# The recurrence's square root computed as exp of half the logarithm, in the table set of the exponentials

## The chip, the cores and the metric

The kernel runs on all 8 cores of one Trainium2 chip. Each core computes two of the 16 sequences, with no exchange between cores. The metric is the device time of the slowest core in microseconds; of several runs the median counts. One execution was also recorded by the hardware profiler, and the rows below are of its slowest core, core 1.

## The reference, cut to what matters

A block with residuals in three parts: half a local-attention network (two layers, `_L0_ffn_ref`), a gated recurrence (`_L0_attn_ref`), and the same network again.

```python
x = x + 0.5 * ffn(layernorm(x))        # two layers of windowed attention and GELU
x = x + recurrence(layernorm(x))
x = x + 0.5 * ffn(layernorm(x))
```

The recurrence, in which the change lies:

```python
gate_x = sigmoid(block_diag(x, ig_w, ig_b))
gate_a = sigmoid(block_diag(x, ag_w, ag_b))
log_a = -8.0 * gate_a * softplus(a_param)
a = exp(log_a)
multiplier = sqrt(clip(1.0 - exp(2.0 * log_a), 1e-07))
normed_x = x * gate_x * multiplier
p = cumprod(a); p_prefix = clip(shift(p), 1e-07)
h = p_prefix * cumsum(normed_x / p_prefix)
```

## The kernel before, in words

A core holds its two sequences of 512 tokens as four tiles of 128 tokens. A **unit** is one sequence's tile in one layer (32 units, numbered n); a **pair** is one tile of both sequences (16 pairs). The first call of the network is pairs 0 to 7, the second is pairs 8 to 15. Between them, each of the four tiles goes through the recurrence once, and these four rounds are woven into the last tiles of the first call and the first tiles of the second. "Round 0" to "round 3" below are the four rounds, one for each tile.

There is no scheduler. Each engine has a table written out by hand (`PE_AT`, `ACT_AT`, `POOL_AT`, `DVE_AT`) which gives each stage of each unit or pair its place in that engine's own order, and an engine does its stages strictly in that order. Between engines there are only counting semaphores. So a stage that waits holds up all that stands behind it on its engine.

ScalarE's functions lie in table sets. The program's `tables(name)` (line 695 is where its load is recorded) issues a table load only if the set named isn't the one loaded last. Three sets are in use: LOG_EXP (natural logarithm and exponential), GELU_TANH and SQRT. Copies, squares and scaled copies issue no load.

A round of the recurrence is, on the engines:

- `x_norm` (VectorE, L1151) writes xn; `x_T` (TensorE) turns it; `copy_x` (ScalarE) writes R_n; `gates` (TensorE, L664).
- `gate_tanh` (ScalarE, L790, set GELU_TANH) writes R_gate, the two tanh halves of the sigmoids.
- `decays` (ScalarE, L799, LOG_EXP) writes exp(2 log a) into R_m.
- `one_less` (VectorE, L1167) makes min(R_m - 1, -1e-7) of R_m in place and raises dv_m.
- `multiplier` (ScalarE, L804, SQRT) calls for its set, waits for dv_m and writes sqrt(-0.25 R_m) into R_m, raising ac_m. This is the operation that changes.
- `sums_of_gate` and `floor` (VectorE, L1145 and L1178), then `prefixes` (ScalarE, L810 and L812, LOG_EXP) writing R_rec and R_pc.
- `gated_x` (VectorE, L1184), then `weigh` (GpSimd, L937), which waits for ac_m and multiplies R_gx by R_m; `weigh_2` (L1190), `sums` (scan R_S, L1145) and `state` (R_h, L1200) on VectorE; `back` on TensorE turns R_h, and `x2` adds it to x.

`multiplier` stands at places 163, 177, 194 and 205 of ScalarE's order. Behind it stand, in round 0, `copy_q` of unit 15 and `mid_norm` (the next stage with a set is a GELU); in round 1, `copy_y0`, `hi` and `copy_x` (next set GELU_TANH); in round 2, `copy_k`, `values` and then `norms` of unit 17 (LOG_EXP); in round 3, at once `exps_0` of unit 16 (LOG_EXP).

Other stages that the prediction follows: `norms` (ScalarE, L716, L719, L721: logarithm, exponential and square over 16 columns), which waits for GpSimd's `clamp` (L888) and which GpSimd's `refine` (L892 to L897) waits for; `rotate` (L884) and `norm_k` (L903) and `less` (L910) on GpSimd; `rope_q` and `rope_k` (L984), `square_sums` (L991) and `row_least` (L1002) on VectorE.

Of the kernel before, what the change touches and what calls it, by code (L numbers as in the profile page):

```python
# [10 lines left out]
ACT = mybir.ActivationFunctionType  # L11
# [171 lines left out]
    return int((digits[j] if isinstance(digits, tuple) else digits)[n])  # L183


LOG_EXP, GELU_TANH, SQRT = "natural_log_exp_and_others", "gelu_and_others", "sqrt_and_others"

QK_SCALE = 8.0
EPS = 1e-5
# [102 lines left out]
def build(nc, x_in, wqkv_in, wo_in, w1_in, w2_in, gate_in, small_in, consts, out):  # L292
    with ExitStack() as ctx:
        def sb(name, shape, dt=F32):
            return ctx.enter_context(nc.sbuf_tensor(name, shape, dt))

        def sem(name):
            return ctx.enter_context(nc.semaphore(name))
# [67 lines left out]
        R_m = sb("R_m", [P, WIDE])  # L366
# [42 lines left out]
        ac_qT, ac_kT, ac_P, ac_OT = sem("ac_qT"), sem("ac_kT"), sem("ac_P"), sem("ac_OT")  # L409
        ac_nb, ac_mT, ac_gl = sem("ac_nb"), sem("ac_mT"), sem("ac_gl")  # L410
        ac_xT, ac_gate, ac_a, ac_m = sem("ac_xT"), sem("ac_gate"), sem("ac_a"), sem("ac_m")
        ac_pc, ac_y0 = sem("ac_pc"), sem("ac_y0")

        po_add, po_k, po_S, po_lo = sem("po_add"), sem("po_k"), sem("po_S"), sem("po_lo")
        po_ve, po_rs, po_nb = sem("po_ve"), sem("po_rs"), sem("po_nb")
# [270 lines left out]
        def _(act):  # L686
            act_once = Once(act)
# [5 lines left out]
            def tables(name):  # L693
                if loaded[0] != name:
                    act.preload_act_table_set(name)  # L695
                    loaded[0] = name
# [102 lines left out]
                act.activation(R_m[:], R_gate[:, 1, :], ACT.Exp, scale=decay[:, 1:2], bias=decay[:, 1:2]).then_inc(ac_a, 1)  # L799

            def multiplier(p):
                tables(SQRT)
                act_once.wait_ge(dv_m, p.ended + 1)
                act.activation(R_m[:], R_m[:], ACT.Sqrt, scale=-0.25).then_inc(ac_m, 1)  # L804

            def prefixes(p):
                tables(LOG_EXP)
# [35 lines left out]
            def exp_of_a(p):  # L843
# [8 lines left out]
                          copy_out=copy_out, exps_0=lambda u: exps(u, 0), exps_1=lambda u: exps(u, 1),  # L852
                          mid_norm=mid_norm, copy_norm=copy_norm, gelu=gelu, copy_x=copy_x, gate_tanh=gate_tanh,
                          decays=decays, multiplier=multiplier, prefixes=prefixes, copy_y0=copy_y0, round_wq=lambda p: round_part(0),
                          round_wk=lambda p: round_part(1), round_wv=lambda p: round_part(2), round_next=round_next,
                          half_bias=half_bias, exp_of_a=exp_of_a, gain_of_w1=gain_of_w1)
# [415 lines left out]
```

## Time and profile before

| | us |
|---|---|
| median of 3 runs | 372.97 (372.39 to 373.15) |
| the profiled execution | 371.33 |
| its span on the slowest core | 369.5 (the cores: 368.8 to 369.5) |
| TensorE busy | 335.8 (91% of the span) |
| VectorE busy | 317.0 (86%) |
| ScalarE busy | 268.5 (73%), 553 instructions |
| GpSimd busy | 264.4 (72%) |

Busy shares are means over the whole span. The profiled execution is 1.64 us below the median of the runs, and its own span is 1.83 us shorter than its time, which is what lies around the first and last instruction. Times inside the trace are us from the span's start. Line numbers are those of the kernel before. In a row of the timeline the columns are start, length, engine, line, operation, output<-inputs, and in brackets the idle time just before it with what ended it.

### The profile page before, as it was taken

What the parts mean: (1) busy time and instruction counts of PE and PEld (TensorE: products, weight loads), DVE (VectorE), ACT (ScalarE), POOL (GpSimd) and SP (SyncE); (2) the same over time, 40 slices, a digit from 0 to 9 for tenths busy, and PEclk for the clock granted to TensorE, in tenths of its full rate; (3) what the DMA queues carried; (4) which work ended last, traced back from release to release, by engine and by line L of the source; (5) the groups of instructions that cost most, each with busy time, mean ns of one, the idle gap of its engine ahead of it and who ended that gap; (6) DMA issues with size and microseconds to landing.
All of it is one profiled execution on the core that took longest, in us unless ns stands there. A gap on an engine that the chain in (4) does not pass through costs nothing.

```text
span 369.5 us, 9919 instructions; the slowest of 8 cores (368.8 to 369.5 us)
## 1 busy us (share of the span) xinstructions
PE 335.8 (91%) x3544; PEld 274.4 (74%) x3544; DVE 317.0 (86%) x1059; ACT 268.5 (73%) x553; POOL 264.4 (72%) x414
## 2 busy tenths in 40 slices
PE   0678999999999999998888778999999999999996
PEld 0457778888888888786665556788888788888874
DVE  3989799978888977988989999998978899987554
ACT  3477586978876877688889985797856996793651
POOL 4689999957977875835347886889766798886220
PEclk9989999999999999999998999999999999999999
DMA  6953100002001101000010210200010211110001
GB/s 158 311 158 85 31 19 3 14 4 58 17 17 31 30 16 32 17 2 1 2 29 0 62 31 0 60 17 11 6 33 2 56 32 32 33 28 3 17 0 43
DMA packets 8865, 13.84 MB, mean 37 GB/s; under 512 B 1264, under 2 KB 3952, under 8 KB 8816
## 3 DMA queue, kind: packets, MB, share of 16 engines
q1 hardware_dynamic: 8816, 13.21, 14.2%
q8 instruction: 28, 0.46, 0.5%
q14 instruction: 21, 0.17, 0.2%
HBM read 5.23 MB, written 0.52 MB: 16 GB/s over the span
## 4 chain that ended last, share of the span: by engine, by line
PE 62%; DVE 14%; POOL 12%; ACT 5%; issue 5%; DMA 1%; SPq 0%; DVEq 0%; POOLq 0%; ACTq 0%
PE banks L530 16%; PE banks L615 11%; PE banks L579 7%; PE banks L595 6%; PE banks L556 5%; PE banks L631 5%; PE banks L506 4%; POOL rot L884 4%; PE banks L508 3%; PE banks L507 3%; POOL S L910 2%; DVE S L1002 2%; DVE ss L991 1%; ACT L695 1%; DMA small<-in_small 1%
## 5 line engine op out<-in xcount | busy, mean ns | idle before, releaser
L884 POOL TENSOR_TENSOR rot<-rot,rsin 128x512 f32<-128x512 f32 x64 | 82.2, 1290 | 6.1 <-DVE rsin L984 6.1
L1002 DVE CUSTOM_DVE_ANT_0 S<-banks,cst,rn 128x128 f32<-128x128 f32 x256 | 72.6, 345 | 9.3 <-PE banks L557 8.7
L910 POOL TENSOR_TENSOR S<-S,mn 128x512 f32<-128x512 f32 x64 | 66.7, 1047 | 15.0 <-DVE mn L1002 14.7
L746 ACT ACTIVATE PT<-banks 128x512 f32<-128x512 f32 x64 | 37.4, 598 | 16.5 <-PE banks L530 16.2
L506 PE MATMUL banks<-wqkv_hi,hT 128*128 128x512 f32 x96 | 45.0, 469 | 4.3 <-POOL hT_lo L877 3.2
L710 ACT ACTIVATE sq<-banks 128x512 f32<-128x512 f32 x64 | 36.4, 598 | 17.2 <-PE banks L508 10.4
L695 ACT ACT_TABLE_LOAD x36 | 46.2, 1283 | 3.5 <-POOL Va L872 2.9
L984 DVE TENSOR_TENSOR rot<-banks,rope 128x512 f32<-128x512 f32 x64 | 43.6, 681 | 4.2 <-ACT sq L710 3.8
L615 PE MATMUL banks<-mT,w 128*128 128x256 f32 (+1 forms) x192 | 44.6, 382 | 0.7 <-ACT mT L689 0.7
L984 DVE TENSOR_TENSOR rsin<-banks,rope 128x512 f32<-128x512 f32 x64 | 43.5, 680 | 0.0
L530 PE MATMUL banks<-cst,rot 128*128 128x128 f32 x256 | 39.3, 281 | 3.2 <-POOL rot L884 1.8
L530 PE MATMUL banks<-cst,S 128*128 128x128 f32 x256 | 38.2, 276 | 4.0 <-POOL S L910 2.6
L508 PE MATMUL banks<-wqkv_lo,hT 128*128 128x512 f32 x96 | 39.3, 409 | 0.0
L507 PE MATMUL banks<-wqkv_hi,hT_lo 128*128 128x512 f32 x96 | 39.0, 406 | 0.0
L615 PEld LDWEIGHTS banks<-mT,w 128*128 128x128 f32 (+1 forms) x192 | 33.0, 178 | 7.9 <-ACT mT L689 1.2
L991 DVE TENSOR_REDUCE ss<-sq 128x16 f32<-128x1024 f32 x32 | 38.6, 1207 | 0.0
L579 PEld LDWEIGHTS banks<-Va,PT 128*64 128x64 f32 x512 | 32.2, 137 | 8.2 <-issue 6.2
L579 PE MATMUL banks<-Va,PT 128*64 128x65 f32 x512 | 36.4, 224 | 1.7 <-DVE rsin L984 0.8
L530 PEld LDWEIGHTS banks<-cst,rot 128*128 128x128 f32 x256 | 30.0, 144 | 9.4 <-POOL rot L884 2.7
L579 PE MATMUL banks<-Vb,PT 128*64 128x65 f32 x512 | 36.5, 224 | 0.0
L530 PEld LDWEIGHTS banks<-cst,S 128*128 128x128 f32 x256 | 29.1, 140 | 9.5 <-POOL S L910 4.4
L556 PE MATMUL banks<-KT,QT 64*64 64x128 f32 x512 | 35.1, 276 | 0.2 <-DVE rsin L984 0.2
(127 smaller groups left out, 812.1 us busy)
## 6 DMA issues: line engine op xcount, KB each, us to landing
Va<-Vb SPq DMA_DIRECT2D x56, 130.0 KB, 2.3
w_in<-in_wqkv SPq DMA_DIRECT2D x3, 256.0 KB, 5.7
w_in<-in_wqkv SPq DMA_DIRECT2D x1, 768.0 KB, 9.0
w<-in_w SPq DMA_DIRECT2D x2, 341.0 KB, 8.1
xs<-in_x SPq DMA_DIRECT2D x4, 128.0 KB, 7.3
wo<-in_wo SPq DMA_DIRECT2D x1, 512.0 KB, 7.0
rope<-in_consts SPq DMA_DIRECT2D x1, 512.0 KB, 8.7
out<-xs SPq DMA_DIRECT2D x4, 128.0 KB, 1.8
```

Of the source, the lines that this page charges most:

```text
L506: pe.matmul(o, hi, wqkv_hi[:, u.layer, cols], start=True, stop=False)
L507: pe.matmul(o, lo, wqkv_hi[:, u.layer, cols], start=False, stop=False)
L508: return pe.matmul(o, hi, wqkv_lo[:, u.layer, cols], start=False, stop=True)
L530: m = pe.transpose(banks[bank][:, P * c:P * (c + 1)], chunk, ident)
L556: pe.matmul(o[0:64], q[:, 0:64], ka, start=True, stop=True)
L579: m = pe.matmul(banks[bank][keys, (DH + 1) * h:(DH + 1) * (h + 1)], PT[:, u.par, half, h, keys], v[:, u.seq, u.tile, 4 * half + h, :], sta ...
L615: m = pe.matmul(banks[bank][0:rows, WIDE * n:WIDE * (n + 1)], w1[:, p.layer, HID * n + first:HID * n + first + rows], mT[:, p.par, :], sta ...
L695: act.preload_act_table_set(name)
L884: pool.tensor_tensor(c4[:, heads], c4[:, heads], s4[:, heads, 1::-1, :], ALU.add).then_inc(po_add, 1)
L910: pool.tensor_tensor(s4, s4, least, ALU.subtract).then_inc(po_S, 1)
L984: m = dve.tensor_tensor(buf[:, u.par, 512 * n:512 * (n + 1)].rearrange("p (h d) -> p h d", d=DH), q3, table, ALU.mult)
L1002: m = dve.tensor_tensor_reduce(S[:, u.par, half, h % 4, :], banks[bank_of("scores", u.n, e)][:, P * j:P * (j + 1)], mask, rn[:, u.n % 4, h ...
```

## The change

`multiplier` calls for LOG_EXP in place of SQRT and does two ScalarE operations in place in R_m: the logarithm of -0.25 R_m, then the exponential of half of it, with a wait on a new semaphore between them. The waits for dv_m and the raising of ac_m stay. No place in any order changes.

```diff
-LOG_EXP, GELU_TANH, SQRT = "natural_log_exp_and_others", "gelu_and_others", "sqrt_and_others"
+LOG_EXP, GELU_TANH = "natural_log_exp_and_others", "gelu_and_others"
...
-        ac_pc, ac_y0 = sem("ac_pc"), sem("ac_y0")
+        ac_pc, ac_y0, ac_lm = sem("ac_pc"), sem("ac_y0"), sem("ac_lm")
...
             def multiplier(p):
-                tables(SQRT)
+                tables(LOG_EXP)
                 act_once.wait_ge(dv_m, p.ended + 1)
-                act.activation(R_m[:], R_m[:], ACT.Sqrt, scale=-0.25).then_inc(ac_m, 1)
+                act.activation(R_m[:], R_m[:], ACT.Ln, scale=-0.25).then_inc(ac_lm, 1)
+                act_once.wait_ge(ac_lm, p.ended + 1)
+                act.activation(R_m[:], R_m[:], ACT.Exp, scale=0.5).then_inc(ac_m, 1)
```

## Rows read from the trace of the kernel before

**Rows 1.** The page: the chain that ended last, by engine.
```profile
PE 62%; DVE 14%; POOL 12%; ACT 5%; issue 5%; DMA 1%; SPq 0%; DVEq 0%; POOLq 0%; ACTq 0%
```
**Rows 2.** Busy time by stretch: stretch, length, then PE, PEld, DVE, ACT, POOL, clock, DMA.
```profile
188.20:250.00 61.80, 53.14 (x513) 40.93 (x512) 61.43 (x177) 51.96 (x105) 45.96 (x70) 0.97 0.13 30
240.00:260.00 20.00, 20.00 (x225) 16.91 (x224) 18.54 (x53) 16.81 (x37) 16.95 (x28) 1.00 0.07 16
```
**Rows 3.** Waits of VectorE, 188.5 to 250 us: total, times, longest.
```profile
DVE rot L984 <- ACT sq L710: 0.8, 1, 0.8
```
**Rows 4.** The page: the group of ScalarE's table loads.
```profile
L695 ACT ACT_TABLE_LOAD x36 | 46.2, 1283 | 3.5 <-POOL Va L872 2.9
```
**Rows 5.** Timeline of ScalarE and VectorE, round 0.
```profile
167.40 1.28 ACT L695 ACT_TABLE_LOAD   x1
168.69 0.42 ACT L804 ACTIVATE R_m<-R_m 128x256 f32<-128x256 f32 x1
169.01 0.58 ACT L689 ACTIVATE QT<-banks 128x512 f32<-128x512 f32 x1
...
167.88 0.28 DVE L1167 TENSOR_SCALAR R_m<-R_m 128x256 f32<-128x256 f32 x1
```
**Rows 6.** Timeline of ScalarE, VectorE and TensorE, round 1.
```profile
184.04 0.42 ACT L804 ACTIVATE R_m<-R_m 128x256 f32<-128x256 f32 x1
184.43 0.77 ACT L689 ACTIVATE Y<-banks 64x256 f32<-64x256 f32 x2
...
183.00 0.29 DVE L1167 TENSOR_SCALAR R_m<-R_m 128x256 f32<-128x256 f32 x1
...
184.01 0.38 PE L530 MATMUL banks<-cst,yn 128*128 128x128 f32 x2
```
**Rows 7.** Timeline of ScalarE, round 2.
```profile
199.20 0.41 ACT L689 ACTIVATE hT<-Y 128x256 fp32r<-128x256 f32 x1
199.62 1.28 ACT L695 ACT_TABLE_LOAD   x1
200.92 0.42 ACT L804 ACTIVATE R_m<-R_m 128x256 f32<-128x256 f32 x1
...
203.62 0.22 ACT L716 ACTIVATE lns<-ss 128x16 f32<-128x16 f32 x1
203.87 0.31 ACT L719 ACTIVATE rn<-lns,root_bias 128x16 f32<-128x16 f32 x1
```
**Rows 8.** Timeline of GpSimd, round 2.
```profile
201.65 0.73 POOL L937 TENSOR_TENSOR R_gx<-R_gx,R_m 128x256 f32<-128x256 f32 x1
202.46 0.49 POOL L888 TENSOR_SCALAR ss<-ss 128x16 f32<-128x16 f32 x1
202.92 1.32 POOL L884 TENSOR_TENSOR rot<-rot,rsin 128x512 f32<-128x512 f32 x1
204.50 0.24 POOL L892 TENSOR_TENSOR rv<-half_rn,ss 128x16 f32<-128x16 f32 x1 [0.26 <-ACT half_rn L721]
...
206.77 1.04 POOL L903 TENSOR_TENSOR rot<-rot,rn 128x512 f32<-128x512 f32 x1
```
**Rows 9.** Timeline of ScalarE and VectorE, round 3.
```profile
212.73 0.42 ACT L804 ACTIVATE R_m<-R_m 128x256 f32<-128x256 f32 x1
...
214.46 0.60 ACT L746 ACTIVATE PT<-banks 128x512 f32<-128x512 f32 x1
...
212.02 0.28 DVE L1167 TENSOR_SCALAR R_m<-R_m 128x256 f32<-128x256 f32 x1
```
**Rows 10.** VectorE's scans and products of the rounds: ns min/median/max; then one of each.
```profile
L1145 DVE TENSOR_TENSOR_SCAN R_S<-R_gx,R_S,zero_col x6: 450/465/1433, 186.4 to 223.5; 128x128 f32<-128x128 f32 x6
L1200 DVE TENSOR_TENSOR R_h<-R_pc,R_S x4: 409/412/694, 176.8 to 225.4; 128x256 f32<-128x256 f32 x4
...
204.25 0.84 DVE L1145 TENSOR_TENSOR_SCAN R_S<-R_gx,R_S,zero_col 128x128 f32<-128x128 f32 x2
...
207.40 0.69 DVE L1200 TENSOR_TENSOR R_h<-R_pc,R_S 128x256 f32<-128x256 f32 x1
```

## The prediction

> **What bounds the kernel now.** I first read the chain that ended last: TensorE has 62% of it, ScalarE only 5% [rows 1]. A mean over the span says little about a change that sits in one stage, so the second view is the busy time by stretch. From 240 us on TensorE is busy for all 20.00 us of 20. In the stretch that holds rounds 2 and 3 and what follows (188.2 to 250 us) TensorE is busy for 53.14 of 61.80 us and ScalarE for 51.96, but VectorE for 61.43 [rows 2]. The third view asks what VectorE waited for there: the whole list is one wait of 0.8 us [rows 3], and it can't lie inside, since the stretch has only 0.37 us in which VectorE isn't busy; it is the wait just ahead, of the operation that was running at the edge. So from 188.2 us, for 60 us, VectorE runs through its order without a stop. A ScalarE that is done earlier inside that stretch shortens it only if it shortens an instruction of VectorE. Ahead of it, rounds 0 and 1 lie at 167 and 184 us, where the work passes from engine to engine and a gain could count; there I follow each place.
>
> **The change in ScalarE time.** Each of the four rounds has one load of SQRT. In rounds 2 and 3 the next function is of LOG_EXP, so the load back goes too; in rounds 0 and 1 the next is a GELU or tanh, and that load stays, now out of LOG_EXP. That is 6 of 36 loads at 1283 ns [rows 4]: 7.7 us less. Added are four 128x256 operations. The root takes 0.42 us [rows 5], and I take this for the logarithm and for the exponential. The exponential must wait for the logarithm: between `lns` (ends 203.84) and `rn` (starts 203.87) that costs 0.03 us [rows 7]. So 0.45 us each, 1.8 us in all. ScalarE is busy for 5.9 us less. This is not yet time of the kernel.
>
> One thing hides inside: a load was called for ahead of the wait for dv_m, so it ran while VectorE was making dv_m. Without the load ScalarE simply waits there.
>
> **Round 0.** ScalarE is free at 167.40 and loads until 168.69; VectorE's `one_less` runs from 167.88 to 168.16 [rows 5]. With no load, the logarithm starts at about 168.2 to 168.3 and the exponential 0.45 us later, at 168.65 to 168.75, where the root starts at 168.69 now. `copy_q` behind it starts 0.32 us after the root [rows 5], and would after the exponential. Gain of the place: 0, between +0.04 and -0.06 us. I take a loss of 0.03 us, as the nearer to the slower of the two starts.
>
> **Round 1.** `one_less` ends at 183.29, the root starts at 184.04 [rows 6]. Logarithm from about 183.4, exponential from 183.85 to 184.27, against an end at 184.46 now. But `copy_y0` behind it starts at 184.43 because the two transposes of yn on TensorE end at 184.39 [rows 6]. It can't start sooner, and the chain to the next QK products runs through it. What gains is `weigh` on GpSimd by 0.19 us; what comes of R_gx ends in VectorE's idle time ahead of 188.2 us. Worth: 0.
>
> **Round 2.** `one_less` is long done. ScalarE ends `hi` at 199.61 and `multiplier` could end at about 200.4, where it ends at 201.34 now [rows 7]. `weigh` is not waiting for it: it has no idle time before it in its row, and starts at 201.65 when GpSimd's step before is done [rows 8]. Then the second load goes, but `norms` of unit 17 needs `clamp`, which ends at 202.95 [rows 8]. So `lns` starts at about 203.0 and not at 203.62 [rows 7]: 0.6 us sooner. GpSimd's `refine` waits 0.26 us for the square behind it, until 204.50 [rows 8]; that wait goes, and then the end of `rotate` at 204.24 is what is late next. Gain on GpSimd: 0.23 us.
>
> Does VectorE get it? Here is a row that says yes. The product R_h starts at 207.40 and takes 0.69 us, where the median of the four is 0.412 [rows 10]; it ends at 208.09, 0.28 us after GpSimd's `norm_k` (206.77 to 207.81) ends [rows 8]. So it stood until GpSimd was through. With `norm_k` 0.23 us sooner, R_h ends 0.23 us sooner, and all that follows on VectorE with it. The Trainium skill (SBUF — State Buffer, who interferes with whom) has the rule for this: a VectorE instruction with two SBUF inputs and a GpSimd instruction reading SBUF exclude each other, and the second to start blocks fully. The row agrees (0.28 us of work behind the end of the other).
>
> **Round 3.** `one_less` ends at 212.30 [rows 9]; ScalarE waits for it, then logarithm and exponential take it to about 213.25. `exps_0` of unit 16 starts at about 213.2 and not at 214.46 [rows 9]: 1.26 us sooner. VectorE is in its unbroken stretch, and this exponential is far ahead of the VectorE stage that needs its product. The wait that takes its place is ScalarE's own, later: `exps_0` of unit 17 and `prefixes` wait for transposes and for `floor`, which are VectorE's pace. Worth: 0, unless it changes which of VectorE and GpSimd comes first somewhere.
>
> **The sum.** -0.23 (round 2) + 0.03 (round 0) = -0.20 us. Against the profiled execution: 371.33 - 0.20 = 371.1 us. The median stands 1.64 us above that execution, so 372.97 - 0.20 = **372.8 us**. Bounds of the unknown: the added pair could cost 0.1 us more at round 0, which is a direct loss. What I can't fix to the tenth is the order of VectorE and GpSimd: one scan of R_S takes 0.465 us at the median and 1.433 at the most [rows 10], so one such meeting more or less is 1.0 us.
>
> What a run of this kernel can tell from no change is about 0.2%, 0.75 us. The forecast is inside that.
>
> **Rivals.**
> 1. *ScalarE sets the pace.* Then the whole time it gains in rounds 1 to 3 counts: 0.19 in round 1, two loads of 1.28 less 0.45, 2.1, in round 2, and 1.26 in round 3, in all 3.55 us, so 369.4 us. For it: in 188.2 to 250 us ScalarE is busy for 84%, and the loads of the rounds do no work. Against it: VectorE's row is 99% and its list of waits is empty [rows 2, 3]. The Trainium skill (ScalarE: Activation LUTs, what ACT_TABLE_LOAD costs) counts 2.66 us for every switch with its drain, which for six switches would be 16 us of ScalarE. In the rows the root starts 1.29 us after the load starts and the load starts 0.01 us behind `hi` [rows 7], so here a switch is 1.28 us. Chance 0.08.
> 2. *A meeting goes away.* GpSimd or TensorE stages that come 0.2 to 1.3 us sooner take a place where VectorE doesn't touch the shared memory path, and one or two blocked scans or normalisations go: 1.0 to 1.9 us, near 371.5. For it: the longest scan is held for 0.97 us over the median [rows 10], so there are blocked ones to be freed. Against it: `less` and `rotate` on GpSimd follow VectorE's own results, so they shift together. Chance 0.22.
> 3. *A meeting is added*, the case on the slower side. `sums` of round 2 runs from 204.25 to 205.09 [rows 10], beside small steps of `refine`; the `rotate` behind them starts at 205.36 now and about 205.13 after. If GpSimd is another 0.5 us sooner, or VectorE as much later, the second scan starts behind a `rotate` of 1.3 us and is held for 1.0 us. It decides at 0.46 us (205.13 against 204.67, where the second scan starts). The price is 1.0 us on the engine that has no slack, and with the 0.2 us lost: 372.97 + 1.0 = 374.0. Such an edge exists at other meetings too. Chance 0.16.
> 4. *The change doesn't do what it says:* the logarithm or exponential takes much more than the root, or a load stays at each round. Then rounds 0 and 1 each lose 0.45 us or more on the path, about 373.9. Chance 0.04.
>
> **How the numbers follow.** The forecast has 0.50, with its own range 372.3 to 373.4 (half a meeting, 0.5 us, to each side, and 0.1 more at round 0). Faster by over 0.2%: rivals 1 and 2, 0.30. Slower by over 0.2%: rivals 3 and 4, 0.20. The range must reach one meeting of 1.0 to 1.5 us to each side: 372.8 - 1.5 = 371.3 and 372.8 + 1.3 = 374.1. It leaves out rival 1 and the tails of 2 and 3.
>
> **What would show it.** In the profile after: 30 loads; L804's line as two operations of 0.42 us, 0.03 apart. Round 0: the exponential starts within 0.1 us of where the root did. Round 1: `copy_y0` still starts with the end of the yn transposes. Round 2: `lns` starts right behind `clamp`, and `rv` has no wait. Round 3: ScalarE idle ahead of the logarithm. In all rounds VectorE still without waits from 188 us on. The prediction is wrong if VectorE's busy time in 188 to 250 us differs by more than 0.7 us with the count the same, since then the meetings have moved; or if VectorE does wait and the stretch is shorter nonetheless, since then ScalarE had set the pace through some stage I took for covered.

## The result, and the profile after

The changed kernel takes 371.58 us (median of 6 runs, 371.36 to 372.07) where the kernel before takes 372.92 in the same comparison (371.96 to 373.15). The ratio is 0.9971, with a 95% interval of 0.9959 to 0.9982. Run again twice beside other kernels, it came to 0.9984 (0.9972 to 0.9997) and 0.9985 (0.9973 to 0.9998). So it is faster, by 0.15% to 0.3%, 0.6 to 1.1 us. The forecast was 0.2 us. Executions in which the cores of a die ran at a much lower granted clock and took 6 to 12% longer are left out of these ratios and of every count below.

The profiled execution after (371.58 us, span 369.8 on core 1) is no shorter than the profiled one of before. The traces have to be read by distances inside them, since the two differ by 0.5 us before the rounds begin: `one_less` of round 0 starts at 168.40 and not at 167.88, and the kernel is unchanged up to there. First the page, with the chain by engine and the loads, which answer to [rows 1] and [rows 4]:

```profile
PE 64%; DVE 14%; POOL 12%; issue 4%; ACT 4%; DMA 1%; SPq 0%; DVEq 0%; POOLq 0%; ACTq 0%
...
L695 ACT ACT_TABLE_LOAD x30 | 38.5, 1283 | 3.4 <-POOL Va L874 2.9
```

Six loads are gone. The stretch of [rows 2] and the waits of [rows 3], after:

```profile
188.20:250.00 61.80, 53.10 (x514) 41.30 (x514) 61.03 (x175) 47.95 (x104) 45.97 (x71) 0.97 0.13 30
```

```profile
DVE rot L986 <- ACT sq L710: 1.0, 1, 1.0
```

ScalarE is busy for 4.0 us less there (47.95 against 51.96), and for 6.0 us less in the whole execution (262.5 against 268.5), where 5.9 was worked out. VectorE's one wait is again the one at the edge of the stretch; behind it VectorE is busy throughout, as before.

The four rounds in the timeline of ScalarE after, with `one_less` of round 0 on VectorE. L804 is now the logarithm and L806 the exponential:

```profile
168.71 0.42 ACT L804 ACTIVATE R_m<-R_m 128x256 f32<-128x256 f32 x1 [0.81 <-DVE R_m L1169]
169.16 0.42 ACT L806 ACTIVATE R_m<-R_m 128x256 f32<-128x256 f32 x1
169.49 0.58 ACT L689 ACTIVATE QT<-banks 128x512 f32<-128x512 f32 x1
...
168.40 0.28 DVE L1169 TENSOR_SCALAR R_m<-R_m 128x256 f32<-128x256 f32 x1
...
183.80 0.42 ACT L804 ACTIVATE R_m<-R_m 128x256 f32<-128x256 f32 x1 [0.58 <-DVE R_m L1169]
184.25 0.42 ACT L806 ACTIVATE R_m<-R_m 128x256 f32<-128x256 f32 x1
184.91 0.77 ACT L689 ACTIVATE Y<-banks 64x256 f32<-64x256 f32 x2 [0.24 <-PE banks L530]
...
200.46 0.42 ACT L806 ACTIVATE R_m<-R_m 128x256 f32<-128x256 f32 x1
...
203.49 0.22 ACT L716 ACTIVATE lns<-ss 128x16 f32<-128x16 f32 x1 [1.44 <-POOL ss L890]
...
212.56 0.42 ACT L804 ACTIVATE R_m<-R_m 128x256 f32<-128x256 f32 x1 [0.64 <-DVE R_m L1169]
...
213.33 0.58 ACT L746 ACTIVATE PT<-banks 128x512 f32<-128x512 f32 x1
```

The loads have turned into idle time: 0.81, 0.58, 1.44 and 0.64 us in which ScalarE waits for VectorE or GpSimd. In round 0 `copy_q` starts 1.09 us after the start of `one_less`, where it was 1.13 [rows 5]. In round 1 `copy_y0` waits 0.24 us for the transposes of yn.

Round 2 on GpSimd and VectorE, where the 0.23 us was to come from:

```profile
202.97 0.49 POOL L890 TENSOR_SCALAR ss<-ss 128x16 f32<-128x16 f32 x1
203.43 1.33 POOL L886 TENSOR_TENSOR rot<-rot,rsin 128x512 f32<-128x512 f32 x1
204.71 0.22 POOL L894 TENSOR_TENSOR rv<-half_rn,ss 128x16 f32<-128x16 f32 x1
...
207.00 1.04 POOL L905 TENSOR_TENSOR rot<-rot,rn 128x512 f32<-128x512 f32 x1
```

```profile
207.90 0.42 DVE L1202 TENSOR_TENSOR R_h<-R_pc,R_S 128x256 f32<-128x256 f32 x1
```

The wait of `refine` is gone and R_h takes 0.42 us instead of 0.69 [rows 10]. VectorE's time from the first `one_less` to the last is 43.8 us, where it was 44.1. That holds on all 8 cores, and is the whole gain of this trace.

So the trace shows 0.3 us, and the timed runs 0.6 to 1.1 us. The experiments are about the rest.

### The profile page after: what moved, and what is told of

Same layout as the page of the kernel before. It is cut to its first block, busy times and chain, and to the rows that moved or that the text cites. A ratio compares the mean times of both kernels' runs of the same rounds, so it can differ in the third digit from the quotient of the medians.

```text
span 369.8 us, 9917 instructions; the slowest of 8 cores (368.7 to 369.8 us)
## 1 busy us (share of the span) xinstructions
PE 336.0 (91%) x3544; PEld 275.1 (74%) x3544; DVE 317.9 (86%) x1059; ACT 262.5 (71%) x551; POOL 264.6 (72%) x414
## 4 chain that ended last, share of the span: by engine, by line
PE 64%; DVE 14%; POOL 12%; issue 4%; ACT 4%; DMA 1%; SPq 0%; DVEq 0%; POOLq 0%; ACTq 0%
PE banks L530 16%; PE banks L615 11%; PE banks L595 7%; PE banks L579 7%; PE banks L556 5%; PE banks L631 5%; PE banks L506 4%; POOL rot L886 4%; PE banks L508 3%; PE banks L507 3%; POOL S L912 2%; DVE S L1004 2%; DVE ss L993 1%; DMA small<-in_small 1%; POOL rot L905 1%
```

## The experiments

Each was timed in 5 rounds beside the kernel before. A **distance** below is VectorE's time from its first `one_less` to its last, to 0.1 us, read on each of the 8 cores. A **long core** is a core in one execution whose span is 370.2 us or more.

**The kernel before, as a kernel of its own.** No edit.

> The kernel before, unchanged, as a kernel of its own. Its profiled execution of before (371.33 us) was faster than all six timed runs (371.96 to 373.15), so the two traces can't show the whole measured difference of 1.3 us. Theory A (only the 0.25 us that the traces show come from the rounds; the rest is spread between executions): the distance on VectorE from the first to the last R_m operation (L1167) is 44.1 us on every core again, and this kernel's median lies within 0.3 us of the kernel before. Theory B (the kernel before has in most executions a further loss of about 1 us in the rounds which its one profile missed): the distance is 44.8 us or more on some core of the new profile.

Measured: ratio 0.9996 (0.9984 to 1.0008), so the same time, as it must be. Theory B was right about the further loss. The profile has two cores, 0 and 5, that are unlike the others:

```profile
core 0: 370.7 us, clock 0.981
...
core 2: 369.2 us, clock 0.984
...
core 5: 370.3 us, clock 0.981
```

Their distances are 44.8 us; the other six have 44.1. VectorE's waits on core 0 between 190 and 240 us, where core 2 has none:

```profile
DVE R_G L1145 <- ACT R_gate L790: 0.5, 1, 0.5
DVE R_m L1167 <- ACT R_m L799: 0.4, 1, 0.4
```

And TensorE in three stretches of 4 us, first core 0, then core 2 (columns as in [rows 2], the clock third from the end):

```profile
198.00:202.00 4.00, 3.06 (x11) 2.01 (x10) 4.00 (x12) 3.94 (x9) 2.60 (x5) 0.72 0.00 0
202.00:206.00 4.00, 3.91 (x19) 2.46 (x22) 4.00 (x8) 3.49 (x8) 3.48 (x7) 0.50 0.31 70
206.00:210.00 4.00, 3.04 (x41) 2.48 (x34) 4.00 (x17) 2.65 (x5) 3.82 (x4) 0.92 0.30 74
```

```profile
198.00:202.00 4.00, 2.36 (x11) 1.47 (x11) 4.00 (x11) 3.93 (x8) 2.62 (x5) 1.00 0.00 0
202.00:206.00 4.00, 3.51 (x44) 2.55 (x44) 4.00 (x9) 3.90 (x8) 3.50 (x7) 1.00 0.32 73
206.00:210.00 4.00, 2.00 (x10) 1.31 (x10) 4.00 (x20) 3.94 (x7) 3.78 (x5) 1.00 0.30 71
```

On core 0 the granted clock is at its lower level, 1.2 GHz, for all of 202 to 206 us. TensorE's timeline there shows what that does, core 0 first, then core 2:

```profile
198.87 0.50 PE L506 MATMUL banks<-wqkv_hi,hT 128*128 128x512 f32 x1 [0.81 <-ACT Y L689]
...
202.50 0.79 PE L506 MATMUL banks<-wqkv_hi,hT 128*128 128x512 f32 x1
203.09 0.63 PE L507 MATMUL banks<-wqkv_hi,hT_lo 128*128 128x512 f32 x1
...
206.97 0.44 PE L530 MATMUL banks<-cst,xn 128*128 128x128 f32 x2
...
208.81 1.13 PE L664 MATMUL banks<-R_n,gate_w 128*128 128x256 f32 x4 [0.96 <-ACT R_n L689]
```

```profile
202.00 0.51 PE L506 MATMUL banks<-wqkv_hi,hT 128*128 128x512 f32 x1 [0.76 <-ACT Vb L689]
202.34 0.40 PE L507 MATMUL banks<-wqkv_hi,hT_lo 128*128 128x512 f32 x1
...
204.63 0.44 PE L530 MATMUL banks<-cst,xn 128*128 128x128 f32 x2
...
206.47 1.13 PE L664 MATMUL banks<-R_n,gate_w 128*128 128x256 f32 x4 [0.96 <-ACT R_n L689]
```

A product of 128x512 takes 0.63 us in place of 0.40. The transposes of xn come 2.34 us later on core 0 (0.5 of it was there before the rounds), the gates as much later, and `gate_tanh` and `decays`, each behind a load of its own, reach VectorE too late: there are the two waits. So on such a core VectorE isn't the engine that sets the pace of round 3; TensorE and ScalarE are, and the distance is 0.7 us longer. The wait of 0.81 us for `copy_y0` ahead of it doesn't set core 0 apart, since core 2 has the same. Later core 2 waits 0.76 us for the copy of the values of unit 17, which stands behind `multiplier` and its load; on core 0 the slow products end so late that next to nothing of that wait is left (the product at 202.50 has no idle time noted before it).

How often: 22 of 216 core executions of the kernel before were long in this comparison, and 10 of 88 of the same code run as a kernel of its own. The metric takes the slowest of 8 cores: 17 of the 27 executions had a long one. (In the two later comparisons the kernel before had 19 of 264 long cores and 16 of 184, and an execution with one in 14 of 33 and 12 of 23.) The slowest core's mean span was 370.31 us, the median core's 369.2. The mean time of the 17 executions was 372.47 us, that of the other 10 was 371.53. The profiled execution on which the prediction rests had none.

**The changed kernel again, twice.** No edit.

> The changed kernel again, beside the others on one chip. Theory A: distance from the first to the last R_m operation of VectorE 43.8 us on every core, ratio to before about 0.999 (0.998 to 1.000). Theory B, or any other gain outside the rounds: ratio 0.997 again.

> The changed kernel once more, for the count of long core executions beside a kernel that has the cause left in (round 3 alone changed). Theory: at most 2 in 100 core executions of 370.2 us or more (2 in 128 so far), where the kernel before and the one with round 3 alone have 7 to 11 in 100; the median core span 0.2 us shorter than theirs.

Measured: 0.9984 and 0.9985, with the intervals above. The first lies in theory A's range (0.998 to 1.000), and B's 0.997 is just outside its interval; but A left out the long cores. The distances are 43.8 us on all 16 cores profiled. Long cores: 0 of 80 and 0 of 80, and 2 of 48 in the first measurement; together 2 of 208, within the 2 in 100 that were expected. The median core's span was 369.0 and 368.9 us, 0.2 us less than the kernel before had beside it. The slowest core's mean was 369.61 us beside 370.31, and 369.70 beside 370.25: 0.7 and 0.55 us less. Nearly all of that is the long cores: the executions of before that had none took 371.53 and 371.47 us in the mean, and the changed kernel took 371.42 and 371.51.

**Round 2 alone.** The others keep the root:

```diff
             def multiplier(p):
+                if p.ended in [2]:
+                    tables(LOG_EXP)
+                    act_once.wait_ge(dv_m, p.ended + 1)
+                    act.activation(R_m[:], R_m[:], ACT.Ln, scale=-0.25).then_inc(ac_lm, 1)
+                    act_once.wait_ge(ac_lm, [2].index(p.ended) + 1)
+                    act.activation(R_m[:], R_m[:], ACT.Exp, scale=0.5).then_inc(ac_m, 1)
+                    return
                 tables(SQRT)
```

> Only the third round (round 2) takes the root as exp of half the logarithm; the other three keep the square root and their loads. Theory (VectorE sets the pace, and what counts is GpSimd's wait for the norms of unit 17): the R_h operation of round 2 takes 0.41 us and not 0.69, and VectorE's distance from the first to the last R_m operation is 43.85 us, as in the changed kernel; time as the changed kernel's. Rival (ScalarE's total time counts, each load a little): two loads of six give a third of the gain.

Measured: 371.34 us, ratio 0.9978 (0.9968 to 0.9988); distances 43.8 to 43.9; 0 of 96 long cores; median core 369.0. All of the gain of the change lies in round 2, with 2 of the 6 loads. The rival falls.

**Rounds 0 and 1 alone**, and **round 3 alone**: the same edit with `[0, 1]` and `[3]` in place of `[2]`.

> Rounds 0 and 1 take the exp of half the logarithm, rounds 2 and 3 keep the square root. Two loads of six go. Theory: nothing is gained; distance between VectorE's first and last R_m operation 44.1 us, 1 core execution in 10 of 370.2 us or more, time within 0.3 us of before. Rival (each load counts): a third of the gain, 0.3 us or more.

> Only round 3 takes the exp of half the logarithm; two loads of six go and the exponential of unit 16 behind it starts 1.26 us sooner. Theory: VectorE sets the pace there, so the distance between VectorE's first and last R_m operation stays 44.1 us, the median core span stays 369.2 to 369.3 us, and about 1 core execution in 10 is 370.2 us or more, as before. Rival (ScalarE's time counts): 0.3 us or more faster at the median core.

Measured: 0.9998 (0.9984 to 1.0012) and 0.9999 (0.9987 to 1.0011). Distances 44.1 to 44.2, except 44.8 on the four cores with the long episode (three and one). Long cores: 6 of 96 and 10 of 96. Median core 369.3 and 369.35, where the kernel before had 369.3 and 369.1. Four of the six loads are worth nothing that can be measured, though `exps_0` of unit 16 starts 1.2 to 1.4 us sooner in round 3.

**Which of round 2's two loads.** Round 2 alone is changed in both; the first keeps the load ahead, the second the one behind:

```diff
                 if p.ended in [2]:
+                    loaded[0] = None
                     tables(LOG_EXP)
```

```diff
                     act.activation(R_m[:], R_m[:], ACT.Exp, scale=0.5).then_inc(ac_m, 1)
+                    loaded[0] = None
                     return
```

> Only round 2 is changed, and a load stays ahead of its logarithm; the one behind is gone. What the first runs showed: every core is 0.25 us faster in the rounds with round 2 changed (GpSimd's refine), and about 1 core execution in 10 of the kernel before is 1 us or more longer (span 370.2 us or more), those where TensorE stays at 0.50 of its clock until 206 us, which with round 2 changed was seen in 0 of 176. Theory 1 (the second part hangs on TensorE's wait for the copy of the values, which stands behind the load ahead): here that copy is 0.45 us later than before, so the long core executions stay, 1 in 10 or more, while the median core gains 0.2 us; time 372.2 or more. Theory 2 (the long ones hang on the norms, behind the second load): none is left, time 371.3.

> Only round 2 is changed, its load ahead is gone, and a load stays behind it, ahead of the norms of unit 17. Theory 1: the copies of K and of the values are early as in the changed kernel, so no core execution of 370.2 us or more; the norms start at about 203.3 us and the square behind them ends ahead of GpSimd's rotate (204.24), so the median core gains 0.2 us too; time 371.3, as with round 2 changed in full. Theory 2: the long ones stay, time 372.2.

(The 0 of 176 is the second measurement of the changed kernel and round 2 alone; with the first measurement it was 2 of 224.)

Measured, load ahead kept: 372.54 us, 1.0005 (0.9991 to 1.0020), 13 of 96 long cores. Load behind kept: 371.48 us, 0.9989 (0.9978 to 0.9999), 1 of 96. Theory 1 holds for the long cores: they go with the load ahead of `multiplier` and the copies of K and the values, not with the one ahead of the norms. The profile with the load kept ahead happened to hold no long core, so how they come about in that kernel isn't seen, nor whether through R_m or through the copies. One step of the expectation missed. With the load kept ahead R_h was freed too (0.42 us at most), but the median core gained nothing (369.2 us, distances 44.1): R_m itself now comes 0.45 us later, `weigh` on GpSimd with it, and VectorE has a new wait.

```profile
DVE R_gx L1198 <- POOL R_gx L945: 0.2, 1, 0.2
```

With the load kept behind, six cores have 43.8 or 43.9 us, and two still 44.1 with R_h at 0.70 us: there the norms of unit 17 start 0.45 us behind the end of `clamp`, where they start 0.03 us behind it with no load, and are just too late for GpSimd.

**The logarithm left out.** The multiplier of this kernel is exp(R_m / 2), with no logarithm, in all rounds:

```diff
                 act_once.wait_ge(dv_m, p.ended + 1)
-                act.activation(R_m[:], R_m[:], ACT.Ln, scale=-0.25).then_inc(ac_lm, 1)
-                act_once.wait_ge(ac_lm, p.ended + 1)
                 act.activation(R_m[:], R_m[:], ACT.Exp, scale=0.5).then_inc(ac_m, 1)
```

> The changed kernel with the exponential alone: the logarithm and its wait are left out in all four rounds (the multiplier is then exp of half of R_m). It prices the added operation. Theory: in round 0 copy_q behind it can't start before TensorE's transposes end, in round 1 likewise, in rounds 2 and 3 VectorE sets the pace, so the time is the changed kernel's within 0.2 us. Rival (the added 0.45 us counts at round 0): 0.3 to 0.5 us faster than the changed kernel.

Measured: 371.36 us, ratio to before 0.9993 (0.9983 to 1.0003), median core 369.1, distances 43.7 to 43.8, 3 of 96 long cores. That is the changed kernel's time (371.4 to 371.6, median core 368.9 to 369.3): the added operation costs nothing that shows in the time, and 0.05 us in the distances.

**All 36 loads kept, with the logarithm.**

```diff
             def multiplier(p):
+                loaded[0] = None
                 tables(LOG_EXP)
...
                 act.activation(R_m[:], R_m[:], ACT.Exp, scale=0.5).then_inc(ac_m, 1)
+                loaded[0] = None
```

> Logarithm and exponential as in the changed kernel, but each round loads the table set ahead of them and again behind them, so that there are 36 loads where there were 36 before. Theory: the added operation alone costs ScalarE 0.45 us in each round; at round 0 it is on the path (0.45 us), at round 1 hidden by the transposes of yn up to about 0.1 us, at rounds 2 and 3 hidden under VectorE unless refine's wait grows (0.26 us now, 0.7 us then, so VectorE's R_h waits longer by 0.45 us). In all 0.5 to 1.3 us slower than before, 373.4 to 374.2. Rival (the operation is free because ScalarE has slack at 73%): same as before.

Measured: 376.03 us, ratio 1.0099 (1.0084 to 1.0113), 3.7 us slower. Both theories missed it, and mine by a factor of three. The spans of the profiled execution run from 371.5 to 374.3 us. The first step is already in round 0. TensorE's wait for `mid_norm` (nb), which stands behind `multiplier` and `copy_q`, was 1.45 us on all 8 cores of before and is 1.90 us here. On 7 of the 8 cores TensorE's clock then falls to its lower level for 3.4 us, between 170.5 and 176 us, where it stays at 1.00 on every core of before. Core 7, the slowest, first before and then with the loads kept, and its stretch behind that wait (columns as in [rows 2]):

```profile
169.57 0.44 PE L530 MATMUL banks<-cst,nb 128*128 128x128 f32 x2 [1.45 <-ACT nb L759]
```

```profile
171.10 0.44 PE L530 MATMUL banks<-cst,nb 128*128 128x128 f32 x2 [1.90 <-ACT nb L759]
...
172.00:176.00 4.00, 4.00 (x37) 3.29 (x28) 3.36 (x16) 2.14 (x3) 1.09 (x1) 0.57 0.00 0
```

On these seven cores `one_less` of round 1 comes 17.0 to 17.2 us behind that of round 0, where it was 15.1. On core 2, which escapes this, it comes 15.6 us behind; it has the shortest span, and its distance is 47.0 us. VectorE has these four idle times there between 184 and 196 us, where core 2 of before had two, 0.23 and 0.86 us:

```profile
185.36 0.42 DVE L1194 TENSOR_TENSOR R_gx<-R_gx,R_rec 128x256 f32<-128x256 f32 x1 [0.68 <-POOL R_gx L941]
188.62 0.69 DVE L988 TENSOR_TENSOR rot<-banks,rope 128x512 f32<-128x512 f32 x1 [1.28 <-ACT sq L710]
191.73 0.42 DVE L1209 TENSOR_TENSOR xs<-banks,xs 128x256 f32<-128x256 f32 x1 [0.29 <-PE banks L530]
194.08 0.86 DVE L1149 TENSOR_TENSOR_SCAN R_G<-R_gate,R_G,one_col 128x128 f32<-128x128 f32 x2 [0.40 <-ACT R_gate L790]
```

Set against core 2 of before, VectorE is 0.44 us later behind round 0, as much again from round 1 on (`copy_y0` now starts behind the exponential, 0.39 us later than before), and then up to 1.3 us later still by 194 us. Between 185 and 194 us nothing was added, but TensorE's clock was 0.84 and 0.73 in the stretches 184 to 188 and 188 to 192, which on before's core 2 are at 1.00. The columns are those of [rows 2]:

```profile
184.00:188.00 4.00, 2.17 (x9) 1.64 (x9) 2.58 (x9) 1.95 (x7) 2.68 (x5) 0.84 0.00 0
188.00:192.00 4.00, 3.74 (x15) 2.83 (x14) 3.09 (x6) 2.84 (x7) 1.61 (x3) 0.73 0.00 0
```

So 0.45 us of ScalarE in rounds 0 and 1 brings as much more idle time of TensorE with it, and behind that the price of a slower clock, which is the larger part.

## Why the prediction was right, and where it wasn't

*What bounds.* Right for the cores that it looked at: VectorE has no wait in 60 us on any core without the long episode. Not right for the kernel's time, which is that of the slowest of 8 cores. In about half of the executions that core is a long one. All six profiled cores whose clock stays low to 206 us have VectorE waiting twice, for 0.8 to 1.0 us together, and a distance 0.7 us longer. The profiled execution had no such core.

*Rounds 0, 1 and 3.* Worth nothing, as forecast: in place of a loss of 0.03 us round 0 had a gain of 0.04, `copy_y0` waits for the transposes, and rounds 0 and 1 together and round 3 alone measure as no change.

*Round 2.* Right in mechanism and size. `lns` starts 0.03 us behind `clamp`, `refine` has no wait, and R_h is freed and takes 0.27 us less, where 0.23 was worked out. Round 2 alone gives the whole gain. The rule of the Trainium skill on the shared path (SBUF — State Buffer, who interferes with whom) holds: R_h ends 0.28 us after GpSimd's `norm_k` in both traces, at 208.09 behind 207.81 and now at 208.32 behind 208.04, and with `norm_k` 0.27 us sooner against VectorE's `one_less` it has nothing left to wait for.

*The sum.* This step was wrong: "The median stands 1.64 us above that execution, so 372.97 - 0.20". The gap of 1.64 us was not a constant. It holds the long cores, and the change removes nearly all of them (2 of 208 against 22 of 216). The slowest core's mean span fell by 0.7 and 0.55 us, of which the median core's gain is 0.2. The missing term, 0.35 to 0.5 us, is about twice the one that was worked out. Of the 0.2 us itself at most 0.1 reaches the metric, by the executions without a long core. The likeliest case was within 0.2%, with 0.50; the measured ratios are 0.9971, 0.9984 and 0.9985, one outside of that bound and two inside. The median times, 371.6, 371.4 and 371.5 us, lie in the whole range (371.3 to 374.1) but below the forecast's own (372.3 to 373.4). That the whole range held them is luck: its lower end was put there for a meeting that goes away, and none did beyond R_h.

*Rivals.* The first, that ScalarE sets the pace, was refuted as stated (3.55 us); only on the long cores, one in 10, does VectorE wait for ScalarE, and there ScalarE is late behind a slow TensorE. The second, a meeting that goes away, was not what gave the rest: the scan of R_S takes up to 1.432 us, where it was 1.433, and the longest pair of yn 2.06 us in both traces. The third and fourth didn't come. None named the clock, though [rows 2] has it at 0.97 for the stretch, with 1.00 behind it.

*The long episode.* The load ahead of the copies is shown to be what the long cores hang on. The traces also show in what form. In the four profiles that keep round 2 as it was, TensorE's clock is low for 3.4 us on 10 of 32 cores and for 6.8 us on 6, each time from between 198.3 and 200.1 us on. In the six profiles without that load it is low for 3.4 us on 29 of 48 cores, from 197.8 to 200.2 us on, and never for 6.8 there. So the episode comes no less often, and is shorter. Core 0 of before run again, and core 0 of the changed kernel:

```profile
199.80:203.20 3.40, 3.18 (x10) 1.88 (x9) 3.40 (x10) 3.37 (x5) 3.13 (x6) 0.50 0.00 0
203.20:206.60 3.40, 3.40 (x30) 2.46 (x32) 3.40 (x7) 2.86 (x7) 2.96 (x5) 0.50 0.37 83
```

```profile
199.60:203.00 3.40, 3.40 (x10) 2.41 (x9) 3.40 (x9) 1.91 (x5) 2.97 (x5) 0.50 0.00 0
203.00:206.40 3.40, 2.94 (x43) 2.06 (x41) 3.40 (x7) 2.63 (x7) 3.23 (x6) 1.00 0.37 83
```

*What stays open.* Why the clock comes back after 3.4 us on one core and after 6.8 on another isn't settled. With the load kept ahead, 4 of 8 cores had the short episode and none the long one, in the one profile there is. A kernel that fills TensorE's idle time with other work was not tried. And the change has a side that the timings hide. Behind round 3, from between 217 and 220 us on, TensorE's clock is low for 3.4 us or more on 19 of 24 cores of the changed kernel, and on none of 24 of the kernel before and rounds 0 and 1 alone; round 2 alone and round 3 alone have it on 4 of 8 each. Mostly it costs nothing. On one core (the changed kernel's third measurement, core 1, 370.1 us) it lasted 6.8 us, and behind it VectorE waited 0.7 us for transposes. Whether the 2 long cores in 208 are of this kind is not shown.

## What to carry to other kernels

A table load that runs ahead of a wait runs in that wait's time. Taking it out is worth only what lies between the end of the wait and the end of the load, and nothing where the next stage waits for something else; of six loads of 1.28 us, two counted here. In a stretch bound by another engine, being early is worth nothing, but being late isn't free: 0.45 us added in each of four rounds, with the loads kept, cost 3.7 us, twice the sum. And where the slowest of several cores is the metric, compare the spans of all cores over several executions before taking one profile as the kernel: a rare event on one core is a common event of the maximum.

## What the runs showed of the hardware

The lower clock comes in short episodes, and not on all cores. In the same execution of the same program, core 2 of the kernel before had 1.00 throughout 198 to 210 us and core 0 had 0.50 for 6.8 us. Ahead of the fall on core 0 TensorE had been busy for 2.40 of 3.80 us (196.0 to 199.8), with gaps of up to 0.8 us; core 2 was busy for the same 2.40 us in the same stage (195.5 to 199.3), and its clock stayed. At the lower level a 128x512 product has 0.63 us against 0.40.

A switch of table set is 1.28 us in every one of the 30 and 36 loads. The load starts 0.01 to 0.03 us behind the operation ahead of it, and the next operation 0.01 to 0.02 us behind the load wherever it was ready (two of the 36 had 0.07 and 0.96 us). The Trainium skill (ScalarE: Activation LUTs, what ACT_TABLE_LOAD costs) counts a drain on top, 2.66 us in all; by that figure, as an estimate, two loads in round 2 would have given 5.3 us of ScalarE, and the rows show 2.6. The logarithm and the exponential each took what the root took, 0.42 us.
